# Graph and attention stages joined into pipelines by node tile

**Profile.** One profiled execution on the slowest core, in us unless ns is written; L12 is line 12 of the kernel. 1 busy time (PEld: TensorE's weight loads), 2 busy tenths in 40 slices (PEclk: granted clock), 3 DMA queues, 4 the chain that ended last, 5 costly groups with the idle time before them and its releaser, 6 DMA issues. The chain is left out here.

```text
span 1110.3 us, 14935 instructions
## 1 busy us (share of the span) xinstructions
PE 926.0 (83%) x5666; PEld 583.7 (53%) x5666; DVE 464.6 (42%) x1198; ACT 228.4 (21%) x453; POOL 205.6 (19%) x226
## 2 busy tenths in 40 slices
PE   1778889999999988998888988987847885799990
PEld 0335455566567864576544545555333454477770
DVE  7548720232221122312167767765554335322231
ACT  1346621122100001300212232221301121111110
POOL 2100000000100002000177777771010000211103
PEclk9998999999999996998569999999557796799995
DMA  6100000000100121002133333331037840111102
GB/s 181 43 1 1 1 1 1 1 11 29 39 1 1 36 71 46 1 1 67 43 105 104 107 104 103 105 105 26 0 98 198 222 129 23 39 35 34 29 20 80
DMA packets 37742, 62.24 MB, mean 56 GB/s; under 512 B 6634, under 2 KB 26654, under 8 KB 37510
## 3 DMA queue, kind: packets, MB, share of 16 engines
q1 hardware_dynamic: 28307, 36.63, 11.6%
q0 software_dynamic: 8976, 24.52, 7.8%
q10 hardware_dynamic: 384, 0.07, 0.0%
HBM read 57.06 MB, written 4.15 MB: 55 GB/s over the span
## 5 line engine op out<-in xcount | busy, mean ns | idle before, releaser
L1420 POOL DMA_INDIRECT ee_got<-table,src_idx x160 | 153.8, 962 | 48.7 <-issue 48.0
L937 DVE COPY rl_sums<-rl_sum 128x375 f32<-128x375 f32 (+1 forms) x64 | 31.0, 484 | 197.5 <-PE rl_sum L826 197.3
L862 PE MATMUL rl_acc<-wide_weights,rl_sums 128*125 128x256 f32 x320 | 82.1, 387 | 0.8 <-issue 0.8
L1212 PE MATMUL la_bank<-edge_units,m 128*128 128x512 f32 (+1 forms) x108 | 63.4, 670 | 12.6 <-ACT edge_units L1218 7.4
L826 PE MATMUL rl_sum<-counts,xs 125*128 125x375 bf16 (+1 forms) x480 | 71.5, 301 | 2.7 <-PEq L2396 2.7
L826 PE MATMUL rl_sum<-counts,rl_hs 125*128 125x375 bf16 (+1 forms) x480 | 70.0, 297 | 1.4 <-DVE rl_hs L918 1.1
L557 PE MATMUL ce_ps<-ce_keys,ce_low 128*125 128x480 bf16 x158 | 48.5, 406 | 25.4 <-DVE ce_keys L529 14.3
L862 PEld LDWEIGHTS rl_acc<-wide_weights,rl_sums 128*125 128x125 f32 x320 | 55.7, 187 | 19.0 <-DVE rl_sums L937 10.7
L826 PEld LDWEIGHTS rl_sum<-counts,xs 125*128 125x128 bf16 x480 | 46.1, 99 | 29.2 <-issue 12.3
L1514 PE MATMUL ee_tp<-m,edge_units 64*128 64x256 f32 x320 | 51.0, 430 | 12.0 <-ACT edge_units L1218 6.2
L576 ACT CAST counts<-ce_ps 125x480 f32 x79 | 50.0, 633 | 53.1 <-PE ce_ps L559 44.3
(11 more groups left out here) (426 smaller groups left out, 1374.7 us busy)
## 6 DMA issues: line engine op xcount, KB each, us to landing
experts_w<-e_dram SPq DMA_DIRECT2D x16, 682.0 KB
experts_w<-e_dram SPq DMA_DIRECT2D x8, 570.0 KB
ee_got<-table,src_idx POOLq DMA_INDIRECT x160
expert_results<-mx_y SPq DMA_DIRECT2D x17, 128.0 KB, 1.7
wide_weights<-W_dram SPq DMA_DIRECT2D x2, 1024.0 KB, 17.7
wide_weights<-W_dram SPq DMA_DIRECT2D x8, 256.0 KB, 2.6
wide_weights<-f_dram SPq DMA_DIRECT2D x8, 256.0 KB, 2.8
f<-f_dram SPq DMA_DIRECT2D x1, 2048.0 KB, 7.8
```

The lines of the kernel that those rows point to most:

```text
L862: last = nc.tensor.matmul(out_of(t), sums[:, k % 3, (t - lo) * P:(t - lo) * P + P], B["W"][:, c, r, :], start=(layer == 1 and at == 0 and ...
L1212: nc.tensor.matmul(bank[:], K.buf["m123"][0:rows_in, layer, :], self.r[0:rows_in, cols], start=True, stop=True).then_inc(self.made, 1)
L1420: nc.gpsimd.indirect_dma_start(got[:, n % BUFS, j, :], None, table, bass.IndirectOffsetOnAxis(ap=B["src_idx"][:, T:T + 1], axis=0)).then_i ...
```

**Starting point.**

| | before |
|---|---|
| time, median of 3 runs | 1108.39 us (1106.33 to 1112.02) |
| profiled execution, time | 1112.0 us |
| its span | 1110.3 us |
| granted clock, mean | 0.898 |
| busy PE, DVE, ACT, POOL | 926.0, 464.6, 228.4, 205.6 us |

**Computes.**

```
_L0_gnn_ref(x, W1, self_w1, b1, W2, self_w2, b2, edge_index, edge_type)
_L0_mix_ref(x, Wqkv, bqkv, Wproj, bproj, temperature)
_L0_ffn_ref(x, router_w, router_b, W1, b1, W2, b2)      # 32 experts of 64 hidden, one per node
_L1_gnn_ref(h, edge_index, edge_sh, edge_rbf, ...)      # 20,000 edges
_L1_mix_ref(x, W_qkv, W_out, b_out)
_L1_ffn_ref(...)        # RMS norm, causal attention of 4 heads, then 8 experts, two per node
```

```
x  = x + relu(hidden @ W2[expert] + b2[expert])            # end of the first feed forward
h  = layernorm(x)                                          # second norm
up0, up1 = h[:, :64] @ W_up0, h1 @ W_up1                   # table that the edges gather from, h1 = h[:, 64:] as 64 x 3
message sums per node -> four 64-channel parts m[y], y = 0..3
A[y]  = m[y] @ W_lin;  B[y] = polynomial(A[0], A[1]^2 + A[2]^2 + A[3]^2) * A[y]
o[y]  = B[y] @ WB + h[y] @ Wsc, then part 0 is normed over the nodes, parts 1 to 3 divided by their root mean square
x  = x + o + linear_attention(h) @ W_out + b_out
xn = layernorm(x);  r = rmsnorm(xn);  q, k, v = r @ wq, r @ wk, r @ wv;  q, k rotated;  causal attention
```

**Modification.** The second norm, its transposes and the edge tables become part of the feed forward's stage and follow tile by tile behind its last product; each tile has a norm of its own. The node update puts tiles 0 to 2 on partitions 0 to 63 and tiles 3 and 4 on 64 to 127, 375 columns wide (the last 125 of the upper half are zero); the statistics of the two halves are joined by small matmuls, and the output projection is added up in the same banks. The third norm, the RMS norm, the query rows and the attention become one stage, with seven experts' loads in it and the eighth in the stage after. The RMS norm's scale is worked out from the variance. In the first stage a product of the mixing layer is spread over three slots, and its other steps are moved; the edge stage leaves out the gathers of three tiles that hold only padding.

```diff
+SPLIT = DST_GROUPS[0][1]
+WIDTH = SPLIT * P
+def half_of(t):
+    return slice(C * (t >= SPLIT), C * (t >= SPLIT) + C)
+def place_of(t):
+    lo = P * (t - SPLIT if t >= SPLIT else t)
+    return slice(lo, lo + P)
...
-    PRODUCT, FACTOR, TURN = 4, 26, 30
+    PRODUCT, FACTOR, TURN = 2, 29, 32
+    AHEAD = 5
...
-    LOW_BUFS, KEY_BUFS = 3, 4
+    LOW_BUFS, KEY_BUFS = 3, 5
...
+        def turn_rows(t):
+            pe.wait_ge(normed, t + 1)
+            if t >= 2:
+                pe.wait_ge(staged, t - 1)
+            for c in range(2):
+                last = nc.tensor.transpose(PS[t % 2][:, P * c:P * c + P], xn[:, t, 128 * c:128 * c + 128], B["ident"][0:P, 0:P])
+            last.then_inc(xT_turned, 1)
+            if t >= 2:
+                pe.wait_ge(hT_copied, t - 1)
+            rows = half_of(t)
+            for i in range(4):
+                last = nc.tensor.matmul(PS[2 + t % 2][rows, P * i:P * i + P], part(t, i), B["ident"][0:P, 0:P], start=True, stop=True, tile_position=(0, rows.start), skip_group_check=True)
+            last.then_inc(hT_turned, 1)
+        def up_rows(t):
+            pe.wait_ge(xT_copied, t + 1)
+            pe.wait_ge(hT_copied, t + 1)
+            rows = half_of(t)
+            for i in range(4):
+                last = nc.tensor.matmul(PS[t % 2][0:P, C * i:C * i + C], hT[rows, i, place_of(t)], B["c64"][rows, C * (i > 0):C * (i > 0) + C], start=True, stop=True,
+                                        tile_position=(rows.start, 0), skip_group_check=True)
+            last.then_inc(up_made, 1)
         for t in range(NT):
             if t >= 2:
                 pe.wait_ge(taken, t - 1)
             for k in range(KC):
                 nc.tensor.matmul(PS[6 + t % 2][0:P, 0:D], hidT[:, k, nodes(t)], f2[:, k, :], start=(k == 0), stop=False)
             nc.tensor.matmul(PS[6 + t % 2][0:P, 0:D], hotT[:, nodes(t)], B["f2b"][:], start=False, stop=True).then_inc(summed, 1)
+            if t == 0:
+                pe.wait_ge(S["gnn1_loaded"], 80)
+            if t >= 2:
+                up_rows(t - 2)
+            if t >= 1:
+                turn_rows(t - 1)
+        up_rows(NT - 2)
+        for u in range(2):
+            network.pe(u, PS[4 + u % 2], u - 1)
+        turn_rows(NT - 1)
+        up_rows(NT - 1)
+        for u in range(2, 6):
+            network.pe(u, PS[4 + u % 2], u - 1)
...
+        for t in range(NT):
+            act.wait_ge(var_ready, t + 1)
+            nc.scalar.activation(std[:, t:t + 1], var[:, t:t + 1], ACT.Sqrt).then_inc(std_ready, 1)
+            act.wait_ge(hT_turned, t + 1)
+            rows = half_of(t)
+            nc.scalar.copy(hT[rows, :, place_of(t)], PS[2 + t % 2][rows, 0:4 * P].rearrange("p (c n) -> p c n", c=4)).then_inc(hT_copied, 1)
+            nc.scalar.copy(xT[:, :, nodes(t)], PS[t % 2][:, 0:2 * P].rearrange("p (c n) -> p c n", c=2)).then_inc(xT_copied, 1)
+        for u in range(6):
+            network.act(u, PS[4 + u % 2])
     @K.block.vector
...
+        def take(t):
+            dve.wait_ge(up_made, t + 1)
+            nc.vector.tensor_copy(rows[:, t, :, :], PS[t % 2][0:P, 0:D].rearrange("p (x c) -> p x c", x=4)).then_inc(staged, 1)
         for t in range(NT):
             dve.wait_ge(summed, t + 1)
             nc.vector.tensor_scalar(extra[:, t, :], PS[6 + t % 2][0:P, 0:D], 0.0, None, ALU.max).then_inc(taken, 1)
             dve.wait_ge(taken, t + 1)
-            nc.vector.tensor_tensor(x[:, t, :], x[:, t, :], extra[:, t, :], ALU.add)
...
+            ch.step(nc.vector.tensor_tensor(x[:, t, :], x[:, t, :], extra[:, t, :], ALU.add))
+            ch.step(nc.vector.bn_stats(st[:, t, :], x[:, t, :]))
+            ch.step(nc.vector.bn_aggr(mv[:, t, :], st[:, t, :]))
+            nc.vector.tensor_scalar(var[:, t:t + 1], mv[:, t, 1:2], 1e-5, None, ALU.add).then_inc(var_ready, 1)
+            dve.wait_ge(std_ready, t + 1)
+            ch.step(nc.vector.reciprocal(rstd[:, t:t + 1], std[:, t:t + 1]))
+            nc.vector.tensor_scalar(xn[:, t, :], x[:, t, :], mv[:, t, 0:1], rstd[:, t:t + 1], ALU.subtract, ALU.mult).then_inc(normed, 1)
+            if t >= 2:
+                take(t - 2)
+        take(NT - 2)
+        take(NT - 1)
...
+                if T >= USED:
+                    continue
...
+        pe.wait_ge(zeroed, 1)
+        for y in range(4):
+            for t in (0, 3, 1, 4, 2):
+                rows = half_of(t)
+                nc.tensor.matmul(PS[y][rows, place_of(t)], msgs[:, t, C * y:C * y + C], B["ident"][0:P, 0:P], start=True, stop=True, tile_position=(0, rows.start), skip_group_check=True)
+            nc.tensor.matmul(PS[y][sides[1], P * (NT - SPLIT):WIDTH], nothing[:], B["ident"][0:P, 0:P], start=True, stop=True, tile_position=(0, C),
+                             skip_group_check=True).then_inc(turned, 1)
+        for y in range(4):
+            if y % 2 == 0:
+                pe.wait_ge(copied_even, y // 2 + 1)
+            else:
+                pe.wait_ge(copied_odd, y // 2 + 1)
+            for rows, W in zip(sides, weights(2 * C, y)):
+                last = nc.tensor.matmul(PS[4 + y][rows, 0:WIDTH], W, mT[rows, y, :], start=True, stop=True, tile_position=(rows.start, rows.start), skip_group_check=True)
+            last.then_inc(made, 1)
+        for y in range(4):
+            for rows, W in zip(sides, weights(sc, y)):
+                nc.tensor.matmul(PS[y][rows, 0:WIDTH], W, hT[rows, y, :], start=True, stop=False, tile_position=(rows.start, rows.start), skip_group_check=True)
+        for y in range(4):
+            pe.wait_ge(products, y + 1)
+            for rows, W in zip(sides, weights(4 * C, y)):
+                last = nc.tensor.matmul(PS[y][rows, 0:WIDTH], W, Bt[rows, y, :], start=False, stop=True, tile_position=(rows.start, rows.start), skip_group_check=True)
+            last.then_inc(made2, 1)
+        pe.wait_ge(twin_ready, 4)
+        pe.wait_ge(taken, 4)
+        pe.wait_ge(squared, 3)
+        pe.wait_ge(moments, 1)
+        for i, rows in enumerate(sides):
+            nc.tensor.matmul(PS[5 + i][:, 0:2], twin[rows, :], mv[rows, :], start=True, stop=True, tile_position=(rows.start, 0), skip_group_check=True).then_inc(shared, 1)
+        pe.wait_ge(taken2, 4)
+        for t in range(4):
+            nc.tensor.matmul(PS[t][0:P, 0:D], outT[:, nodes(t)], B["wout1"][:], start=True, stop=False, skip_group_check=True)
+        pe.wait_ge(powers, 3)
+        for y in range(3):
+            last = nc.tensor.matmul(PS[7][:, 0:1], twin[:], vs[:, y:y + 1], start=(y == 0), stop=(y == 2), skip_group_check=True)
+        last.then_inc(shared, 1)
+        nc.tensor.matmul(PS[4][0:P, 0:D], outT[:, nodes(4)], B["wout1"][:], start=True, stop=False, skip_group_check=True)
+        pe.wait_ge(normed, 2)
+        pe.wait_ge(normed_too, 2)
+        for t in range(NT):
+            rows = half_of(t)
             for y in range(4):
...
+                out = PS[t][0:P, 0:C] if y == 0 else PS[t][0:P, C:D].rearrange("p (c x) -> p c x", x=3)[:, :, y - 1]
+                last = nc.tensor.matmul(out, o[rows, y, place_of(t)], B["ident"][rows, rows], start=False, stop=(y == 3), tile_position=(rows.start, 0), skip_group_check=True)
             last.then_inc(back, 1)
...
+        dve.wait_ge(std_ready, 1)
+        ch.step(nc.vector.reciprocal(rstd[:], std[:]))
+        nc.vector.scalar_tensor_tensor(shift[:], mv[:, :, 0], -1.0, rstd[:, 0, :], ALU.mult, ALU.mult).then_inc(scaled, 1)
+        for t in range(NT):
+            dve.wait_ge(normed, t + 1)
+            nc.vector.scalar_tensor_tensor(h[:, t, :], xn[:, t, :], rstd[:, 1, t:t + 1], weight, ALU.mult, ALU.mult).then_inc(h_ready, 1)
+            if t >= 2:
+                rotate(t - 2)
+        rotate(NT - 2)
+        rotate(NT - 1)
...
+        turn_rows(0)
+        pe.wait_ge(S["attn_loaded"], 80)
+        for t in range(NT):
+            if t + 1 < NT:
+                turn_rows(t + 1)
+            product(t)
+            if t >= 2:
+                turn(t - 2)
+        turn(NT - 2)
+        turn(NT - 1)
...
-                load_experts(nc, K, A, w13, w2, (0,))
-                layer_norm(nc, K, banks(NT, "ln3"), "ln3", B["x"], xn, B["actT"])
-                attention_consts(nc, K)
+                load_experts(nc, K, A, w13, w2, range(NE - 1))
+                consts_made = attention_consts(nc, K)
+                bank = [K.psum(f"ca_bank{i}", [128, 1024]) for i in range(4)]
+                front_done, scratch = attention_front(nc, K, [b[:, 512 * i:512 * i + 512] for b in bank[0:3] for i in range(2)], B["x"], xn, row(K, "ln1"), B["h"], B["actT"], qT, kT, v)
+                causal_attention(nc, K, bank, front_done, consts_made, scratch, qT, kT, v, B["actT"])
             with stage() as banks:
-                load_experts(nc, K, A, w13, w2, (1,))
-                rms_norm(nc, K, banks(NT, "rn1"), "rn1", xn, row(K, "ln1"), B["h"], B["actT"])
-            with stage() as banks:
-                load_experts(nc, K, A, w13, w2, (2,))
```

(104 more changed lines are left out.)

279 lines of the change are left out of this document (153 added, 126 removed).

**Effect.** The edit saved 2.8% of the run time.

The changed kernel takes 1078.0 us, median of 4 runs (1072.0 to 1080.0), beside 1107.4 us (1102.5 to 1112.0) for the kernel before: a ratio of 0.972, 95% interval 0.968 to 0.976. The forecast was 1063 us, with a range of 1049 to 1079.

A forecast was written before the change was run, and what follows sets the result against it. Stage ends wait for all engines, and three stretches run at a low TensorE clock with no engine full. Savings of 10, 21, 12.5 and perhaps 2 us were summed to 45 off 1108.4, giving 1063 us, range 1049 to 1079.

The forecast's parts named there:

- no engine is full: In the three changed stretches, TensorE's granted clock is mostly 0.52 to 0.59 of full and no engine is full.
- the chain: Node stage and projection: the dependent steps, followed after the change to about 25 us, from 46.4 us before.
- Nodes: Node stage and projection, 46.4 us before: both partition halves used, projection under the statistics, about 25 us left; saves 21 us.
- 16 products of 313 columns: Node stage: these products, 8.6 us, become 8 of 375 columns; elementwise steps shrink from 625 columns to 375.
- Attention front: Third norm to first attention scores, 37.6 us before: joined stages no longer wait for SyncE; 25 us left, saves 12.5 us.
- the arrival of the weights: Joined attention stage: the weights' last issue comes 6.5 us after the start, about 9 us with landing.
- The fear that seven experts in a row hold the stage open: Joined attention stage: part of the strongest opposite case, ending at 1115 us; slower by over 0.5% had chance 0.01.
- Tables: Feed forward's last sum to edge stage, 33.5 us before: norm, transposes and table products moved behind the sums; saves 10 us.
- the sums: Feed forward's last products: work of tiles 0 to 3 put behind them adds 5.4 us before the last sum.
- the tail behind them: Last sum to edge stage, 18 us: norm chain 3, transposes, copy and product 5, six edge units 9, start 1.
- The gathers left out: Edge stage: three gathers left out save nothing, because TensorE, not GpSimd, ends that stage.
- The first stage: First stage: its finer slots are worth perhaps 2 us.

**Why the prediction was right in its direction and 15 us short.**

The time of 1078.0 us lies one microsecond inside the forecast's upper end of 1079, and two of the four runs lie above it: the direction was foreseen, that the range held was close.

**The main cause of the measured outcome.** The kernel is 29 us faster because two stretches became shorter: the node update with its projection (46.4 to 28.6 us), where TensorE's three groups of channel products at half the clock, 25.6 us in a row, became 8.4 us on both halves of the partitions at the full clock; and the stretch from the third norm to the first attention scores (37.6 to 26.6 us), where stage ends and a wait for SyncE went away. With the node update and the projection alone put back the kernel took 1087.5 us, with the attention front alone put back into four stages 1091.5, in place of 1078.0. The kernel before with only the tables joined to the feed forward took 1111.3 us: nothing of the gain was there. Beside a kernel with the same tables, the other parts together give 33 us with the tables joined (1111.3 to 1078.0) and 37 with them apart (1107.4 to 1070.1). Put back one at a time, the four parts that were tried differ from the changed kernel by 9.5 (nodes), 13.5 (attention front), 1.7 (first stage, within the noise) and -7.9 us (tables), 16.8 in all and not 29.4; how the rest comes about isn't shown.

**What bounds the changed stretches.** It was forecast that TensorE's clock there is mostly 0.52 to 0.59 of full and that no engine is full. The clock was so. The second half holds from the third norm to the scores: TensorE was busy for 4.66 of the 20 us from 820 to 840, and with the front put back into four stages an issue of SyncE of 7.13 us again held a stage's end while TensorE was idle for 4.25 us. It is wrong for most of the node update and for half of the stretch from the feed forward's last product to the edge stage. TensorE was busy for 28.6 of the first 30 us of the node update, at a granted clock of 0.50 to 0.55, and for all of the 15 us from 529.3 to 544.3, at 0.50. There its work was the bound, and not only the chain.

**Nodes, 21 us forecast, 17.8 measured.** The forecast followed the chain to about 25 us, and the stretch took 28.6. It read 16 products of 313 columns that become 8 of 375. The 16 are instructions, two for each product: 8 products stayed 8, and what they gain comes from running in pairs on the two halves and from the clock. The forecast doesn't list its links, so which one was mis-sized can't be read from it; the link that grew is the way back to the nodes, from 4.46 to 7.58 us. On both halves it is a plain product added into the bank of the projection, 40 instructions in place of 20. The Trainium skill's page "TensorEngine Tiling (Array Packing)", section "Restrictions", has it that tiling by columns disables the transpose mode for 32-bit input; no run here tries such a transpose, but the way in, which puts its results on either half by such a tile, is written with plain products, and its 20 instructions (3.39 us) became 48 (40 and 8). The stretch is also not worth the same in every setting: with the old node stage in the otherwise changed kernel it took 40.7 us and not 46.4, since the first two groups of its products ran at a higher clock (4.6 and 4.4 us there, 8.6 and 8.5 before). And the changed stage has its own low clock: the way back ran at 0.52.

**Attention front, 12.5 us forecast, 11.0 measured.** Right, with 25 us forecast for a stretch of 26.6. The step that was short is the arrival of the weights: 9 us were forecast and it took 10.2, of which 1.2 us lie ahead of SyncE's first issue; before, that issue came at the start of the stage. The fear that seven experts in a row hold the stage open didn't come true: they were issued ten microseconds before its end.

**Tables, 10 us forecast, 5.0 measured in the stretch, none in the time.** This is the step that failed. The forecast had the products of the feed forward's last layer (the sums) grow by 5.4 us, and they grew by 6.1. It had the tail behind them at 18 us, and it took 22.4: the norm of the last tile 4.8 us for 3, of which the square root stood 1.5 behind copies on ScalarE; transposes, copy and product 5.5 for 5; the six units of the edge network 9.7 for 9; and 2.2 for 1 from the last unit's product to the edge stage. That the last tile waited 3.7 us behind two of the network's products isn't an item of its own, since TensorE was busy with them and they were in the sum. The stretch's gain doesn't arrive in the time either. With the tables apart the otherwise changed kernel took 1070.1 us, 8 less by its median; with them joined alone the kernel before became 0.4% slower (interval 0.1 to 0.7%). Why joining costs more elsewhere than it gains stays open.

**The edge stage was forecast not to change and took 3.6 us more.** The gathers left out save nothing, as forecast: 221.4 us with 157 gathers and the old node stage, 221.7 with 160 before. But the sum assumed that an untouched stage keeps its time, and that is wrong here. Over eight kernels it took 216.3 to 225.6 us, by when TensorE's clock was low in it, with joined tables in the shortest as in the longest. With two products more in waits at its start, 3.4 us of work at the low clock, it took 216.3 us in the profiled execution; the kernel took 1073.0 us (1070.8 to 1077.1), which these runs don't tell from the changed kernel's 1072.0 to 1080.0.

**The first stage, 2 us forecast, 2.6 lost in the profiled execution.** The old order put back gave 147.8 us for the stage and 1079.7 for the kernel. The order is worth nothing that these runs can tell; both have stretches at half the clock.

So of the 45.5 us of the sum, 12.7 were missing in the spans: 5.0 in the tables, 3.2 in the nodes, 1.5 in the attention, 4.6 in the first stage and 3.6 in the edge stage, less 5.2 that untouched stretches gave. The rest of the 15, 2.4 us, is that the profiled execution of before lay 3.6 us above the 1108.4 from which the sum starts, and that of the changed kernel 1.2 above its median.

**What to carry to other kernels.**

Read for each stretch which engine is full before counting a gain: a mean over a stage, or over 20 us across its end, can hide that TensorE works without a gap at half its clock. Count a gain from joined stages only for chains in which no engine is full; where TensorE is already the bound, as among the sums, work moved under it is paid for there, and the clock decides what is left. When the sum of such gains is a few per cent, put a margin on every untouched stage in which TensorE's clock moves: here one stage alone differed by up to 9 us from kernel to kernel with nearly the same work. Filling a wait of TensorE at the start of a long stage is worth a try, but judge it by the time of the whole kernel over several runs: here the stage was 9 us shorter in one execution and the kernel's gain wasn't clear.

**What the runs showed of the hardware.**

- **Two halves side by side.** Both at a granted clock of 1.00, the products of `h` with 64 by 64 weights took 4.38 us with the old node stage in the changed kernel (8 products, each two instructions, of some 313 columns: 2500 columns, 1.75 ns each), and 2.69 us on both halves (8 of 375, in pairs on opposite corners of the array: 3000 columns, 0.90 ns each). The page "TensorEngine Tiling (Array Packing)" of the Trainium skill, section "Theoretical Speedup", gives up to 2x for a dimension of at most 64; these runs agree, with 1.94x for each column.
- **More work and an earlier rise of the clock.** With two products added in waits of TensorE, it was busy for 9.12 of the first ten microseconds of the edge stage in place of 6.35, the granted clock of the next ten was 0.89 in place of 0.50, and the stage took 216.3 us in place of 225.3. The Trainium skill's page "TensorE: Matmul & The Clock Gate", section "What's actually happening", says that "the default state is throttled, and activity releases the throttle"; this run agrees. The kernel with the tables apart reached 0.84 in the same ten microseconds, after TensorE had been busy for 6.35 as well, so that this pair alone doesn't show why the clock rose.
- **A fall of the clock amid work.** In the changed kernel it was 0.53 from 646 to 656 us with TensorE busy for 9.31 us of the ten, after a stretch (642 to 646 us) in which TensorE was busy for 1.4 to 1.6 of every 2 us. With the tables apart TensorE was busy for 1.3 to 1.4 of every 2 us in the same stretch (643 to 647 us), and the clock of the ten microseconds from 647 us on was 1.00. What decides between the two wasn't isolated.
